# First source numbers turned ahead of the rest, and 34 chunks of a graph layer gathered from x and summed as 32-bit floats

## Chip, core and metric

The kernel runs on one core of a Trainium2 chip. The metric is the device time of one execution in microseconds, median of several runs. TensorE is called PE here, VectorE DVE, ScalarE ACT, GpSimd POOL, SyncE SP.

## The reference, cut to what matters

```python
# x (6250, 128) f32; src, dst, edge_type (200000,) i32, dst sorted; W_rel (65, 128, 128)
seg  = dst * 65 + edge_type
sums = segment_sum(x[src], seg, 6250 * 65).reshape(6250, 65, 128)
cnt  = segment_sum(ones, seg, 6250 * 65).reshape(6250, 65, 1)
agg  = sums / maximum(cnt, 1)
h    = einsum('nri,rio->no', agg, W_rel) + x @ W_root + bias + x @ W_res + b_res
h    = relu((h - mean(h, 0)) * rsqrt(var(h, 0) + 1e-5) * gamma + beta)
out  = layernorm(x + h)
```

Each edge adds the row of its source node to the sum of its target node and edge type. The sums, divided by their counts, are multiplied by the matrix of their type.

## The kernel before

The 200000 edges are cut into 1563 chunks of 128. For each chunk POOL issues an indirect DMA that gathers 128 source rows, one for each partition. DVE writes a matrix of marks (`one_hot`): row e holds a weight at the column of edge e's node and type. PE multiplies the gathered rows by the marks (`aggregate`), so that the sums of up to six nodes by 65 types stand in one of five PSUM banks, and ACT copies the bank to its place in `agg` (`evacuate`). Columns past the sixth node belong to the next chunk and are summed there in a narrow product (`carry_sum`, 66 columns). A chunk's sums need the bank of five chunks before to be copied out; the copy needs `agg_ps`, which PE raises at the end of a chunk.

32 chunks are a group. While the chunks of one group are summed, PE multiplies the group before it by the 65 matrices of `W_rel`, two or three matrices after each chunk (`transform`). The first group has no such work beside it. In its place PE turns x and multiplies it by `W_root + W_res` (`root_transpose`, `root_product`): after chunk 0, 4, 8, ... it turns four tiles, ACT copies them (`root_copy`, behind the copy of that chunk's sums), and after chunk 2, 6, 10, ... PE multiplies them. 128 chunks are a tile: their source and target numbers and types are loaded, compared, counted and turned together.

PE multiplies the gathered rows in the format `float32r`. A row of x is therefore split into two parts, a rounded one (hi) and the rest (lo), and both are multiplied, one after the other, into the same bank. A table `xtab` in DRAM holds both parts of each row, 1024 bytes; ACT and DVE make it from x at the start (`split`), and SP writes it out in five pieces.

The first 18 chunks (`RING`) don't wait for the table. Their rows are gathered from x, 512 bytes each, into the part of `wsb` that later takes the last 18 matrices of `W_rel` (`first_x`); ACT rounds each (`first_rows`), DVE makes the rest (`first_rest`), and PE multiplies the two parts. The later chunks are gathered from `xtab` into a ring of 18 buffers `xg`, and each gather waits until PE is done with the buffer.

SP loads, in this order: the numbers of the first tile (`load_rows(0)`, which waits for POOL's memsets), x, the root matrices, the table's pieces out, the first 47 matrices, the second tile's numbers, then (when the last `first_rest` is done) the last 18 matrices, then a copy of H to DRAM. DVE works on the first tile when all of `load_rows(0)` has landed; it then casts the source numbers, PE turns them, DVE casts them back, and POOL begins to gather.

Lines in the rows below: L515 gathers from x, L525 from the table; L632 own sums, L636 carried sums; L610 root product, L598 root transposes; L667 `transform`; L770 copy of the sums, L780 `root_copy`, L794 `first_rows`; L900 `first_rest`, L1018 `one_hot`; L428 the load of the last matrices.

Of the kernel before, what the change touches and what calls it, by code (L numbers as in the profile page):

```python
# [16 lines left out]
P = 128  # L17
# [6 lines left out]
RING = 18  # L24
NOH = 10
NPS = 6
NRB = 5
HI_AHEAD = 12
LO_AHEAD = 4
# [23 lines left out]
def gnn(nc, x, src, dst, et, w_rel, w_root, bias, w_res, b_res, gamma, beta, out):  # L53
# [53 lines left out]
    def row_loads(t):  # L107
        return 8 + 5 * t if t < NTL - 1 else 8 + 5 * (NTL - 2) + 7

    with ExitStack() as ctx:  # L110
# [75 lines left out]
        WLO = R - RING  # L186
# [51 lines left out]
        w_in = sem("w_in")  # L238
        wroot_in = sem("wroot_in")
# [10 lines left out]
        first_hi = sem("first_hi")  # L250
        first_lo = sem("first_lo")
# [111 lines left out]
        def rows_in_sbuf(c):  # L363
            return xg[c % RING]

# [6 lines left out]
        def _(sp):  # L372
            def load_rows(t):
# [5 lines left out]
                if t == 0:  # L379
                    sp.dma_start(dend[:], dst[E - 1:E].rearrange("(a e) -> a e", a=1).to_broadcast([P, 1])).then_inc(rows_in, 16)  # L380
                if t < NTL - 1:
                    sp.dma_start(srcr[:], rows(src, a, a + n)).then_inc(rows_in, 16)
# [18 lines left out]
            sp.wait_ge(cleared, 3)  # L401
# [11 lines left out]
            for q in range(5):  # L413
# [6 lines left out]
                else:  # L420
# [66 lines left out]
        def _(pool):  # L487
# [26 lines left out]
            for c in range(RING):  # L514
                pool.indirect_dma_start(  # L515
                    out=first_x[:, c, :], out_offset=None, in_=x,
                    in_offset=bass.IndirectOffsetOnAxis(ap=srcT[0][:, c:c + 1], axis=0)).then_inc(gath[c], 16)
            pool.wait_ge(tab_out, 16 * 3)
            pool.wait_ge(tab_rest, 16 * 2)
            for c in range(RING, NCH):  # L520
                t, k = c // TC, c % TC
                if k == 0:
                    pool.wait_ge(colsT_rdy, t + 1)
                pool.wait_ge(agg_ps, c - RING + 2)
                pool.indirect_dma_start(  # L525
                    out=xg[c % RING][:], out_offset=None, in_=xtab.bitcast(F32R),
                    in_offset=bass.IndirectOffsetOnAxis(ap=srcT[t % 2][:, k:k + 1], axis=0)).then_inc(gath[c % RING], 16)
# [17 lines left out]
        def _(pe):  # L545
# [67 lines left out]
            def aggregate(c):  # L613
                o = c % NOH
# [14 lines left out]

                def own_sum(part):  # L630
                    rows = rows_in_sbuf(c)[:, part * F:(part + 1) * F]
                    return nc.tensor.matmul(bank[:, 0:w], rows, onehot[o][:, 0:w], start=(part == 0), stop=(part == 1 and not carried))  # L632

                def carry_sum(part):
                    rows = rows_in_sbuf(c - 1)[:, part * F:(part + 1) * F]
                    return nc.tensor.matmul(bank[:, 0:R + 1], rows, onehot[(c - 1) % NOH][:, W6:W6 + R + 1],  # L636
                                            start=False, stop=(part == 1))

                own_sum(0)
                if carried:  # L640
                    carry_sum(0)
                    own_sum(1)
                    carry_sum(1).then_inc(agg_ps, 1)
                else:
                    own_sum(1).then_inc(agg_ps, 1)
# [5 lines left out]
            def transform(p, lo, hi):  # L651
                if lo == 0:
                    pe.wait_ge(evac, min((p + 1) * GC, NCH))
                    if p == 0:
                        pe.wait_ge(w_in, 32)
# [10 lines left out]
                for r in range(lo, hi):  # L666
                    ins = nc.tensor.matmul(o, wsb[:, r * F:(r + 1) * F], pair_rhs(p, r), start=(r == 0), stop=(r == R - 1))  # L667
# [3 lines left out]
            pe.wait_ge(consts, 7)  # L671
            pe.wait_ge(srcf_rdy, 1)
            nc.tensor.transpose(turn[:, 2 * P:3 * P], srcf[:], ident[:]).then_inc(src_ps, 1)
            sum_matches(0, 0)
# [86 lines left out]
        def _(act):  # L761
# [42 lines left out]
            first_rows(0)  # L804
            first_rows(1)
# [5 lines left out]
            first_rows(2)  # L811
            first_rows(3)
# [5 lines left out]
            for c in range(4, HI_AHEAD):  # L818
                first_rows(c)
            act.wait_ge(tab_out, 16 * 3)  # L820
            offs = ()
            for c in range(NCH):
# [10 lines left out]
                if c + HI_AHEAD < RING:  # L833
                    first_rows(c + HI_AHEAD)
# [48 lines left out]
        def _(dve):  # L883
# [14 lines left out]
            def first_rest(c):  # L898
                dve.wait_ge(first_hi, c + 1)
                nc.vector.scalar_tensor_tensor(out=xg[c][:, F:2 * F], in0=first_x[:, c, :], scalar=1.0,  # L900
                                               in1=xg[c][:, 0:F], op0=ALU.mult, op1=ALU.subtract).then_inc(first_lo, 1)

            def rows_of(t):
# [8 lines left out]
                ins = nc.vector.tensor_copy(srcf[:], srcr[:])  # L912
                if t == 0:
                    ins.then_inc(srcf_rdy, 1)
# [128 lines left out]
            nc.vector.memset(flags[:, NFL:NFL + 1], 0.0)  # L1043
            dve.wait_ge(consts, 7)
# [7 lines left out]
            dve.wait_ge(src_ps, 1)  # L1052
            nc.vector.tensor_copy(srcT[0][:], turn[:, 2 * P:3 * P]).then_inc(src_rdy, 1)  # L1053
# [14 lines left out]
            for c in range(LO_AHEAD):  # L1068
                first_rest(c)
# [222 lines left out]
```

## Time and profile before

| what | value |
|---|---|
| median of 3 runs | 2405.14 us (2402.76 to 2405.75) |
| span of the profiled execution | 2403.0 us, 38063 instructions |
| PE busy | 2051.2 us, 85% of the span |
| POOL busy | 1485.5 us, 62% |
| DVE busy | 1396.7 us, 58% |
| ACT busy | 886.1 us, 37% |
| granted PE clock, mean | 0.935 of full |

The span runs from the first to the last instruction; what lies around it isn't on the page, and the median of the runs is 2.1 us above it. A busy PE is one with a multiplication in flight. The granted clock is a share of 2.4 GHz; its other level, 0.5, is 1.2 GHz.

### The profile page before, as it was taken

The page shows a single profiled execution, that of the slowest core. Times are in us where ns is not written, and L with a number is a line of the kernel's source. Part 1 is how long each engine was busy: PE and PEld are TensorE (multiplying, and loading weights), DVE is VectorE, ACT ScalarE, POOL GpSimd, SP SyncE. Part 2 cuts the span into 40 slices and gives each one's busy share as a digit, 9 for nine tenths or more (in the row PEclk, how much of TensorE's full clock was granted, in tenths as well). Part 3 has the DMA queues.
Part 4 walks back from the last instruction along what each step waited for, and adds up shares of the span by engine and source line. Part 5 has one row for each costly group of instructions (what it writes and reads, how often), then busy time and mean ns, then how long its engine had stood idle before and what let it go on. Part 6 is the DMA issues. An engine that isn't in the chain of part 4 may idle for free.

```text
span 2403.0 us, 38063 instructions
## 1 busy us (share of the span) xinstructions
PE 2051.2 (85%) x13396; PEld 1898.7 (79%) x13396; DVE 1396.7 (58%) x2444; ACT 886.1 (37%) x1651; POOL 1485.5 (62%) x1582
## 2 busy tenths in 40 slices
PE   5798888888888889889888889888988988888987
PEld 3687878878778878877888778777887877778887
DVE  7575565565556556547557457556556555645645
ACT  4333334333333333333333333333333333333333
POOL 6666666666666666666666666666666666666640
PEclk9999989899999989999989989999999989998999
DMA  8643434444443444444343444443343444343433
GB/s 273 162 90 89 96 88 91 94 90 91 94 93 88 90 96 89 90 96 90 88 97 86 91 95 91 91 96 87 89 96 89 90 92 90 88 91 88 91 69 108
DMA packets 244737, 233.86 MB, mean 97 GB/s; under 512 B 27097, under 2 KB 239491, under 8 KB 243907
## 3 DMA queue, kind: packets, MB, share of 16 engines
q0 software_dynamic: 223056, 203.79, 38.1%
q1 hardware_dynamic: 21491, 27.60, 3.7%
q8 instruction: 112, 1.84, 0.3%
q14 instruction: 78, 0.64, 0.1%
HBM read 218.48 MB, written 12.80 MB: 96 GB/s over the span
## 4 chain that ended last, share of the span: by engine, by line
PE 79%; issue 10%; DVE 4%; another core or an unknown queue 3%; ACT 2%; POOL 1%; DMA 1%; ACTq 0%; DVEq 0%; SPq 0%; POOLq 0%
PE tb L667 39%; PE ps L632 29%; PE ps L636 6%; PE tb L560 4%; DVE onehot L1018 2%; ACT agg L770 2%; POOL wsb L515 1%; DVE same L957 1%; DMA wsb<-in_x_dram,srcT 0%; DVE lst L1206 0%; DMA eth<-in_edge_type_dram 0%; PE tb L610 0%; DVE agg L1230 0%; PE tb L580 0%
## 5 line engine op out<-in xcount | busy, mean ns | idle before, releaser
L525 POOL DMA_INDIRECT xg<-xtab,srcT x1545 | 1458.5, 944 | 824.5 <-issue 359.5
L1018 DVE TENSOR_SCALAR onehot<-iota,segT,vT 128x456 fp32r<-128x456 f32 x1563 | 1086.7, 741 | 673.2 <-PE ps L636 423.4
L770 ACT ACTIVATE agg<-ps 128x390 f32 (+1 forms) x1563 | 842.0, 539 | 1454.7 <-PE ps L636 924.2
L667 PE MATMUL tb<-agg,wsb 128*128 128x138 f32 x6370 | 1212.4, 314 | 181.9 <-issue 140.7
L632 PE MATMUL ps<-onehot,xg 128*128 128x390 f32 (+1 forms) x3126 | 1195.2, 447 | 67.1 <-issue 55.9
L667 PEld LDWEIGHTS tb<-agg,wsb 128*128 128x128 f32 x6370 | 921.6, 202 | 219.8 <-issue 170.4
L632 PEld LDWEIGHTS ps<-onehot,xg 128*128 128x128 f32 x3126 | 626.6, 202 | 117.0 <-issue 103.6
L636 PEld LDWEIGHTS ps<-onehot,xg 128*128 128x128 f32 x3028 | 613.8, 203 | 56.8 <-issue 52.8
L636 PE MATMUL ps<-onehot,xg 128*128 128x66 f32 x3028 | 610.5, 202 | 35.9 <-issue 34.2
L957 DVE SCALAR_TENSOR_TENSOR same<-ps,rel 128x1088 bf16<-128x1088 f32 (+3 forms) x96 | 145.5, 1515 | 0.0
L560 PE MATMUL tb<-same,identb 128*128 128x512 bf16 x416 | 114.4, 400 | 26.5 <-DVE same L957 24.9
L1035 DVE SCALAR_TENSOR_TENSOR tmph<-iota,lastg,tb 128x138 f32<-128x138 f32 x49 | 17.6, 359 | 159.7 <-remote 150.8
L560 PEld LDWEIGHTS tb<-same,identb 128*128 128x128 bf16 x416 | 39.7, 100 | 62.2 <-DVE same L957 31.3
L1002 DVE CAST offrow<-tb 1x128 int32<-1x128 f32 x13 | 3.6, 279 | 64.4 <-remote 59.8
L984 DVE COPY vT<-tb 128x128 f32<-128x128 f32 x13 | 3.8, 292 | 58.0 <-remote 46.7
L515 POOL DMA_INDIRECT wsb<-in_x_dram,srcT x18 | 23.1, 1285 | 15.7 <-DVE srcT L1053 10.5
L1040 DVE SCALAR_TENSOR_TENSOR H<-tmph,H 128x138 f32 x49 | 14.9, 305 | 6.4
L755 PE MATMUL ps<-ident,H 128*128 128x128 f32 (+1 forms) x70 | 13.8, 279 | 0.9 <-ACT H L856 0.5
L756 PE MATMUL ps<-agg,ident 128*128 128x128 f32 (+1 forms) x70 | 13.5, 275 | 0.0
L1024 DVE TENSOR_SCALAR H<-tb,cols 128x512 f32<-128x512 f32 (+1 forms) x7 | 7.0, 1005 | 11.1 <-PE tb L610 9.9
L970 DVE RECIPROCAL vrow<-rrow 128x128 f32<-128x128 f32 x13 | 12.3, 945 | 0.0
L755 PEld LDWEIGHTS ps<-ident,H 128*128 128x128 f32 (+1 forms) x70 | 10.6, 191 | 1.6 <-issue 0.9
(133 smaller groups left out, 338.2 us busy)
## 6 DMA issues: line engine op xcount, KB each, us to landing
xg<-xtab,srcT POOLq DMA_INDIRECT x1545
xtab<-agg SPq DMA_DIRECT2D x4, 1536.0 KB
hinit<-H SPq DMA_DIRECT2D x1, 3125.0 KB
agg<-in_x_dram SPq DMA_DIRECT2D x4, 768.0 KB, 7.5
out_dram<-agg SPq DMA_DIRECT2D x6, 448.0 KB, 3.0
dsth<-in_dst_dram SPq DMA_DIRECT2D x23, 64.0 KB
eth<-in_edge_type_dram SPq DMA_DIRECT2D x23, 64.0 KB
srcr<-in_src_dram SPq DMA_DIRECT2D x12, 64.0 KB
```

Of the source, the lines that this page charges most:

```text
L515: pool.indirect_dma_start(out=first_x[:, c, :], out_offset=None, in_=x, in_offset=bass.IndirectOffsetOnAxis(ap=srcT[0][:, c:c + 1], axis=0 ...
L525: pool.indirect_dma_start(out=xg[c % RING][:], out_offset=None, in_=xtab.bitcast(F32R), in_offset=bass.IndirectOffsetOnAxis(ap=srcT[t % 2] ...
L560: ins = nc.tensor.matmul(tally[:].rearrange("p (k e) -> p k e", e=P), identb[:], rows, start=(j == 0 and g == 0 and back == 0), stop=(j == ...
L632: return nc.tensor.matmul(bank[:, 0:w], rows, onehot[o][:, 0:w], start=(part == 0), stop=(part == 1 and not carried))
L636: return nc.tensor.matmul(bank[:, 0:R + 1], rows, onehot[(c - 1) % NOH][:, W6:W6 + R + 1], start=False, stop=(part == 1))
L667: ins = nc.tensor.matmul(o, wsb[:, r * F:(r + 1) * F], pair_rhs(p, r), start=(r == 0), stop=(r == R - 1))
L755: nc.tensor.matmul(rows_ps(b, t)[0:n, :], H[:, i * P:i * P + n], ident[:], start=True, stop=False)
L770: nc.scalar.activation(agg_group(g)[:, :, bass.ds(off, n)], ps[c % NRB][:, 0:n * R].rearrange("f (n r) -> f r n", r=R), ACT.Copy).then_inc ...
L957: nc.vector.scalar_tensor_tensor(out=o, in0=here, scalar=1.0, in1=shifted(lo + j * n + 1, n, EW - lo), op0=ALU.mult, op1=ALU.is_equal).the ...
L1018: nc.vector.tensor_scalar(onehot[o][:].rearrange("p (a b) -> p a b", a=3), iota3[:, :, 0:IW], segT[t % 2][:, k:k + 1], vT[t % 2][:, k:k + ...
L1035: nc.vector.scalar_tensor_tensor(out=tmph[:], in0=iota3[:, 0, 0:WIN], scalar=lastg[:, g:g + 1], in1=tb[g % 2][:, 0:WIN], op0=ALU.is_le, op ...
L1040: nc.vector.scalar_tensor_tensor(out=h, in0=tmph[:], scalar=1.0 / SCALE, in1=h, op0=ALU.mult, op1=ALU.add).then_inc(h_add, 1)
```

## The change

Four things change.

1. The load of the first tile's source numbers is issued first on SP, ahead of the wait for POOL's memsets. DVE casts them, PE turns them and DVE casts them back before anything else of the first tile, so POOL's gathers can start before the targets and types have landed.
2. 34 chunks (`FX`) are gathered from x, into the part of `wsb` of the last 34 matrices. They are no longer split: `first_rows` and `first_rest` are gone. PE multiplies the rows as `float32`, in one product over the marks read as `float32`, and one carried product.
3. The ring of 18 buffers serves chunk 34 and later, so that the first 18 gathers from the table wait for no buffer.
4. 31 matrices, not 47, are loaded first. The load of the other 34 waits until chunk 34 is summed (`agg_ps` 35), and the first `transform` waits for it at matrix 31. The copy of H to DRAM stands behind this wait on SP.

```diff
+FX = 34
-HI_AHEAD = 12
-LO_AHEAD = 4
...
-        WLO = R - RING
+        WLO = R - FX
...
-        def rows_in_sbuf(c):
-            return xg[c % RING]
+        def row_parts(c):
+            return 1 if c < FX else 2
+
+        def rows_in_sbuf(c, part):
+            if c < FX:
+                return first_x[:, c, :]
+            return xg[(c - FX) % RING][:, part * F:(part + 1) * F]
+
+        def marks(c, lo, hi):
+            m = onehot[c % NOH][:, lo:hi]
+            return m.bitcast(F32) if c < FX else m
...
                 if t == 0:
+                    sp.dma_start(srcr[:], rows(src, a, a + n)).then_inc(src_in, 16)
+                    sp.wait_ge(cleared, 3)
                     sp.dma_start(dend[:], dst[E - 1:E].rearrange("(a e) -> a e", a=1).to_broadcast([P, 1])).then_inc(rows_in, 16)
...
-            sp.wait_ge(cleared, 3)
             load_rows(0)
...
-            sp.wait_ge(first_lo, RING)
+            sp.wait_ge(agg_ps, FX + 1)
             sp.dma_start(wsb[:, WLO * F:R * F].rearrange("p (r f) -> p r f", f=F),
-                         w_rel[WLO:R].rearrange("r p f -> p r f")).then_inc(w_in, 16)
+                         w_rel[WLO:R].rearrange("r p f -> p r f")).then_inc(w_late, 16)
...
-            for c in range(RING):
+            for c in range(FX):
                 pool.indirect_dma_start(
                     out=first_x[:, c, :], out_offset=None, in_=x,
-                    in_offset=bass.IndirectOffsetOnAxis(ap=srcT[0][:, c:c + 1], axis=0)).then_inc(gath[c], 16)
+                    in_offset=bass.IndirectOffsetOnAxis(ap=srcT[0][:, c:c + 1], axis=0)).then_inc(first_in[c], 16)
...
-            for c in range(RING, NCH):
-                t, k = c // TC, c % TC
+            for c in range(FX, NCH):
+                t, k, i = c // TC, c % TC, c - FX
...
-                pool.wait_ge(agg_ps, c - RING + 2)
+                if i >= RING:
+                    pool.wait_ge(agg_ps, c - RING + 2)
...
-                if c < RING:
-                    pe.wait_ge(first_lo, c + 1)
+                if c < FX:
+                    pe.wait_ge(first_in[c], 16)
                 else:
-                    pe.wait_ge(gath[c % RING], 16 * (c // RING + 1))
+                    pe.wait_ge(gath[(c - FX) % RING], 16 * ((c - FX) // RING + 1))
...
+                    if p == 0 and r == WLO:
+                        pe.wait_ge(w_late, 16)
...
-            def first_rows(c):
-                act.wait_ge(gath[c], 16)
-                nc.scalar.activation(xg[c][:, 0:F], first_x[:, c, :], ACT.Copy).then_inc(first_hi, 1)
...
-            def first_rest(c):
-                dve.wait_ge(first_hi, c + 1)
-                nc.vector.scalar_tensor_tensor(out=xg[c][:, F:2 * F], in0=first_x[:, c, :], scalar=1.0,
-                                               in1=xg[c][:, 0:F], op0=ALU.mult, op1=ALU.subtract).then_inc(first_lo, 1)
...
+            dve.wait_ge(src_in, 16)
+            nc.vector.tensor_copy(srcf[:], srcr[:]).then_inc(srcf_rdy, 1)
+            dve.wait_ge(src_ps, 1)
+            nc.vector.tensor_copy(srcT[0][:], turn[:, 2 * P:3 * P]).then_inc(src_rdy, 1)
             dve.wait_ge(consts, 7)
...
-            dve.wait_ge(src_ps, 1)
-            nc.vector.tensor_copy(srcT[0][:], turn[:, 2 * P:3 * P]).then_inc(src_rdy, 1)
```

## Rows read from the trace of the kernel before

**Rows 1.** The page's costliest groups: busy us, mean ns, idle before and releaser.
```profile
L525 POOL DMA_INDIRECT xg<-xtab,srcT x1545 | 1458.5, 944 | 824.5 <-issue 359.5
L632 PE MATMUL ps<-onehot,xg 128*128 128x390 f32 (+1 forms) x3126 | 1195.2, 447 | 67.1 <-issue 55.9
L636 PE MATMUL ps<-onehot,xg 128*128 128x66 f32 x3028 | 610.5, 202 | 35.9 <-issue 34.2
```

**Rows 2.** Timeline, start to first gather: start us, duration us, instruction, idle before.
```profile
1.46 0.42 SPq L380 DMA_DIRECT2D dend<-in_dst_dram  x1
1.95 0.41 SPq L382 DMA_DIRECT2D srcr<-in_src_dram  x1
...
4.15 0.52 POOL L511 MEMSET agg<- 128x512 f32 x1
...
11.52 0.16 DVE L909 TENSOR_TENSOR tcol<-dsth,dend 128x1 f32<-128x1 int32 x1 [6.83 <-DMA eth<-in_edge_type_dram]
...
14.64 0.28 DVE L1053 CAST srcT<-tb 128x128 int32<-128x128 f32 x1
...
15.21 1.94 POOL L515 DMA_INDIRECT wsb<-in_x_dram,srcT  x1 [10.54 <-DVE srcT L1053]
```

**Rows 3.** Timeline, gathers from the table on POOL: first, and that of chunk 34.
```profile
45.15 0.95 POOL L525 DMA_INDIRECT xg<-xtab,srcT  x1 [1.63 <-DMA xtab<-agg]
...
67.72 0.94 POOL L525 DMA_INDIRECT xg<-xtab,srcT  x1 [0.30 <-issue]
```

**Rows 4.** Timeline of ACT before its first copy of sums.
```profile
41.65 0.31 ACT L794 ACTIVATE xg<-wsb 128x128 fp32r<-128x128 f32 x1 [3.10 <-DMA wsb<-in_x_dram,srcT]
43.76 0.31 ACT L794 ACTIVATE xg<-wsb 128x128 fp32r<-128x128 f32 x1 [1.80 <-DMA wsb<-in_x_dram,srcT]
44.47 0.50 ACT L770 ACTIVATE agg<-ps 128x390 f32 x1 [0.40 <-issue]
```

**Rows 5.** Timeline of DVE before its first marks.
```profile
37.72 0.89 DVE L900 SCALAR_TENSOR_TENSOR xg<-wsb,xg 128x128 fp32r<-128x128 f32 x4
38.79 0.28 DVE L1002 CAST offrow<-tb 1x128 int32<-1x128 f32 x1 [0.18 <-PE tb L580]
...
39.20 0.72 DVE L1018 TENSOR_SCALAR onehot<-iota,segT,vT 128x456 fp32r<-128x456 f32 x1
```

**Rows 6.** Timeline of PE: four root products' instructions; two parts of one chunk.
```profile
34.35 1.88 PE L610 MATMUL ps<-agg,wsum 128*128 128x512 f32 x4
...
64.22 0.43 PE L632 MATMUL ps<-onehot,xg 128*128 128x390 f32 x1
64.48 0.20 PE L636 MATMUL ps<-onehot,xg 128*128 128x66 f32 x1
64.52 0.42 PE L632 MATMUL ps<-onehot,xg 128*128 128x390 f32 x1
```

**Rows 7.** Timeline of PE in the first group: products and sums it waited for.
```profile
45.71 1.12 PE L610 MATMUL tb<-xT,wsum 128*128 128x512 f32 x2 [2.04 <-ACT xT L780]
...
55.55 1.10 PE L610 MATMUL tb<-xT,wsum 128*128 128x512 f32 x2 [0.94 <-issue]
...
61.81 1.10 PE L610 MATMUL tb<-agg,wsum 128*128 128x512 f32 x2 [2.53 <-ACT agg L780]
...
65.72 1.10 PE L610 MATMUL tb<-xT,wsum 128*128 128x512 f32 x2 [0.18 <-ACT xT L780]
...
74.15 1.81 PE L610 MATMUL tb<-agg,wsum 128*128 128x512 f32 x2 [4.70 <-issue]
...
86.49 0.42 PE L632 MATMUL ps<-onehot,xg 128*128 128x390 f32 x1 [2.09 <-ACT agg L770]
...
87.78 1.07 PE L667 MATMUL tb<-agg,wsb 128*128 128x138 f32 x4 [0.56 <-ACT agg L770]
```

**Rows 8.** Stretches: length, busy us of PE, PEld, DVE, ACT, POOL; PEclk, DMA share, GB/s.
```profile
40.00:45.00 5.00, 3.64 (x14) 3.32 (x14) 5.00 (x12) 1.15 (x4) 2.91 (x3) 0.66 1.04 323
...
60.00:65.00 5.00, 3.19 (x19) 2.74 (x20) 2.40 (x4) 2.71 (x7) 2.82 (x3) 1.00 1.01 235
65.00:70.00 5.00, 4.27 (x26) 3.47 (x25) 4.58 (x8) 1.55 (x5) 3.77 (x4) 1.00 0.46 105
```

**Rows 9.** Timeline of SP's queue: the load of the last 18 matrices.
```profile
55.70 0.72 SPq L428 DMA_DIRECT2D wsb<-in_L_gnn_W_rel_dram  x1
```

More of the change, by code:

```diff
@@ L107, in row_loads @@
     def row_loads(t):
-        return 8 + 5 * t if t < NTL - 1 else 8 + 5 * (NTL - 2) + 7
+        return 7 + 5 * t if t < NTL - 1 else 7 + 5 * (NTL - 2) + 7
     with ExitStack() as ctx:
@@ L238, in gnn @@
         w_in = sem("w_in")
+        w_late = sem("w_late")
         wroot_in = sem("wroot_in")
@@ L249, in gnn @@
         src_rdy = sem("src_rdy")
-        first_hi = sem("first_hi")
-        first_lo = sem("first_lo")
+        src_in = sem("src_in")
+        first_in = [sem(f"first_in{c}") for c in range(FX)]
         rows_rdy = sem("rows_rdy")
@@ L379, in load_rows @@
                 if t == 0:
+                    sp.dma_start(srcr[:], rows(src, a, a + n)).then_inc(src_in, 16)
+                    sp.wait_ge(cleared, 3)
                     sp.dma_start(dend[:], dst[E - 1:E].rearrange("(a e) -> a e", a=1).to_broadcast([P, 1])).then_inc(rows_in, 16)
                 if t < NTL - 1:
-                    sp.dma_start(srcr[:], rows(src, a, a + n)).then_inc(rows_in, 16)
+                    if t >= 1:
+                        sp.dma_start(srcr[:], rows(src, a, a + n)).then_inc(rows_in, 16)
                     for tile, vec in ((dsth, dst), (eth, et)):
@@ L628, in aggregate @@
                 bank = ps[c % NRB]
+                n_own, n_carry = row_parts(c), row_parts(c - 1) if carried else 0
                 def own_sum(part):
-                    rows = rows_in_sbuf(c)[:, part * F:(part + 1) * F]
-                    return nc.tensor.matmul(bank[:, 0:w], rows, onehot[o][:, 0:w], start=(part == 0), stop=(part == 1 and not carried))
+                    return nc.tensor.matmul(bank[:, 0:w], rows_in_sbuf(c, part), marks(c, 0, w), start=(part == 0),
+                                            stop=(part == n_own - 1 and part >= n_carry))
                 def carry_sum(part):
[L635 to L645, printed above, removed]
+                    return nc.tensor.matmul(bank[:, 0:R + 1], rows_in_sbuf(c - 1, part), marks(c - 1, W6, W6 + R + 1),
+                                            start=False, stop=(part == n_carry - 1 and part >= n_own - 1))
+                for part in range(2):
+                    if part < n_own:
+                        ins = own_sum(part)
+                    if part < n_carry:
+                        ins = carry_sum(part)
+                ins.then_inc(agg_ps, 1)
             def pair_rhs(p, r):
@@ L654, in transform @@
                     if p == 0:
-                        pe.wait_ge(w_in, 32)
+                        pe.wait_ge(w_in, 16)
                     if p == 1:
@@ L669, in transform @@
                     ins.then_inc(trans_ps, 1)
-            pe.wait_ge(consts, 7)
+            pe.wait_ge(consts, 2)
             pe.wait_ge(srcf_rdy, 1)
             nc.tensor.transpose(turn[:, 2 * P:3 * P], srcf[:], ident[:]).then_inc(src_ps, 1)
+            pe.wait_ge(consts, 7)
             sum_matches(0, 0)
@@ L803, in _ @@
             root_copy(1)
-            first_rows(0)
-            first_rows(1)
             root_copy(2)
@@ L810, in _ @@
             root_copy(3)
-            first_rows(2)
-            first_rows(3)
             root_copy(4)
@@ L817, in _ @@
             root_up(5)
-            for c in range(4, HI_AHEAD):
-                first_rows(c)
             act.wait_ge(tab_out, 16 * 3)
@@ L911, in rows_of @@
                 b_at = step(nc.vector.tensor_copy(tc(T_B), dsth[:, HALO:HALO + 1]))
-                ins = nc.vector.tensor_copy(srcf[:], srcr[:])
-                if t == 0:
-                    ins.then_inc(srcf_rdy, 1)
+                if t >= 1:
+                    nc.vector.tensor_copy(srcf[:], srcr[:])
                 nc.vector.scalar_tensor_tensor(out=low[:], in0=dsth[:, HALO + 1:EW + 1], scalar=1.0, in1=d, op0=ALU.mult, op1=ALU.is_lt)
@@ L1067, in _ @@
             columns_of(0)
-            for c in range(LO_AHEAD):
-                first_rest(c)
             offsets_of(0)
@@ L1075, in _ @@
                 one_hot(c)
-                if c + LO_AHEAD < RING:
-                    first_rest(c + LO_AHEAD)
                 if 6 <= c < 6 + 4 * (NROOT - UP) and c % 4 == 2:
```

7 lines of the change are left out of this document (2 added, 5 removed).

## The prediction, made before the change was run

> **What bounds the kernel now.** I read the page first, then the timeline of each engine up to 90 us, because the change touches nothing later. On the page PE is busiest, and over the whole span POOL's gathers run 944 ns each, with 824.5 us of waiting between 1545 of them [rows 1]. A gather and its 0.30 us of issue make 1.24 us; 1563 chunks in 2403 us make 1.54 us a chunk. So POOL has slack, it waits for buffers that PE gives back, and the loop goes at the pace of the ring between PE and ACT: sums, copy of the sums, the bank free again. A start that is earlier by some time should therefore end the kernel earlier by about that time. The sum below is only about when chunk 34 and the first transform begin, at 86.5 and 87.8 us [rows 7].
>
> The timeline of the start shows three stages. DVE idles until the types have landed at 11.5 us; from there its chain sets the first marks at 39.2 us [rows 2, 5]. The first copy of sums on ACT begins at 44.47 us, though PE had begun chunk 0 at 40.0: ACT stood in two conversions whose gathers had not landed, 3.10 and 1.80 us [rows 4]. Then 34 chunks pass in 42 us. Are they bound by gathers? No: chunk 34's gather is issued at 67.72 us, 18.8 us before PE sums it [rows 3, 7]. In that stage PE waits for ACT: before the root products 2.04, 0.94, 2.53, 0.18 and 4.70 us, and at the end of the group 2.09 and 0.56 us [rows 7].
>
> **The change part by part.**
>
> *Earlier source numbers.* The source load leaves the line ahead of the targets and types, which go out 1.95 - 1.46 = 0.49 us earlier or so [rows 2], if their time to land stays. The two casts leave DVE's chain; the later one holds it for 0.28 us at most, the earlier one is of the same kind, and by the starts of their neighbours they cost about 0.3 us together. The gathers begin when POOL's memsets end, near 4.7 us, not at 15.2 [rows 2]: 10 us earlier. That gain by itself reaches nobody but ACT, below, since gathers don't bound the 34 chunks. First marks: -0.8 us. The extra gathers before 15 us could hold back the types' load; bound: 0 to -0.8.
>
> *Conversions removed.* Of 18 on DVE, four stand ahead of the first marks (0.89 us), but there DVE then waits for PE until 38.79, so they cost nothing [rows 5]. On ACT, the first copy is freed from the two late gathers: it could begin right behind chunk 0, near 41, so up to -3.5 us. What is late next is PE itself: chunks 1 and 2, which stand ahead of the first root product (45.71), now take longer, and in this stretch the granted clock is 0.66 on average, part of it at 1.2 GHz [rows 8]. With chunk 0 at 39.2, and chunk 0, four transposes and chunks 1 and 2 at 1.2 GHz (1.3 + 0.8 + 2 x 1.7 us), that product would start at 44.7; at 2.4 GHz at about 42.1. Both steps together: -1.0 to -3.6 us; I take -1.5, near the slow end, because of the clock's row.
>
> *Arithmetic.* Before, a part of a chunk takes 64.52 - 64.22 = 0.30 us, own and carried product, so a chunk 0.59 us. A product of 32-bit floats is two instructions on PE: the four at 34.35 are two root products of 512 columns, and advance by (1.88 - 0.59) / 3 = 0.43 us, the last one alone being 0.59 [rows 6]. By columns, 390 give 0.33 us twice. The carried one has 66 columns; its instructions can't advance faster than the weights load, about 0.11 us each by what 128-column ones need, 0.43 x 128 / 512. Together 0.87 us, against 0.59: +0.29 us a chunk (rounded up), 9.9 us over 34 chunks at full clock. How much reaches the path? Chunks 1 and 2 of each turn of four run while ACT copies, and the waits of rows 7 hide them where they are over 0.58 us; where the wait is 0.18 or none (two turns more), they show: 0.4 + 1.2 us. Chunks 3 and 4 of a turn stand ahead of the next copy and show in full, seven turns by 0.58 = 4.1 us. The seven chunks at the group's end are hidden by 2.09 + 0.56 us and a smaller wait. Sum +5.7; bounds 0 and +9.9, more where the clock is halved.
>
> The Trainium skill says the same in another way (FP8 and Floating Point Precision, TensorE Precision Notes): a true 32-bit product is four passes through the array, where the reduced one is a single pass. By that rule the change trades two passes over 390 columns for four, an estimate of 0.33 us a chunk and 11 us in all, so 1.2 us more than by the rows, and it speaks against the change.
>
> *Waits that shrink.* The waits of 2.53, 4.70 and 2.09 us are longer than two chunks. What ACT's copies waited for there isn't fully named in the profile. If it ends at a fixed time, a PE that arrives later simply waits less, and up to 1.95 + 4.12 + 1.5 = 7.6 us come back; if it scales with PE's work, nothing does. I take half, -4.
>
> *Later weights.* The last 18 matrices, 1.18 MB, were issued at 55.70 and the DMA engines stay full until 65 [rows 8, 9]: 9.3 us. So 34 matrices take some 18 us. They are issued when chunk 34 is summed and needed at matrix 31 of 65, 14 chunks later, 21 us at 1.5 us a chunk: hidden, with 3 us to spare. The copy of H to DRAM behind it is needed only by chunk 70. Behind them on SP are loads that are needed at chunk 164. Cost 0; bound +6.
>
> *The ring.* Gathers of chunk 34 and later are issued from the end of 34 gathers at 1.24 to 1.6 us each, about 52 us, not 67.72 [rows 3]. They were ahead before and are further ahead after: 0. PE's new waits are on gathers that landed long before; queued behind it would be all of PE.
>
> Sum: -1.5 + 5.7 - 4 = +0.2 us on a span of 2403.0. The runs' median stands 2.1 us above this span, so 2405.
>
> **Rivals.** What a measurement here can tell from no change is about 0.2%, 4.8 us.
>
> *Faster, the waits vanish.* The first copy comes 3.5 us earlier, the unexplained waits give all 7.6 us back, and the arithmetic shows only in chunks 3 and 4: -3.5 + 4.1 - 7.6 = -7, 2398. For it: the waits are longer than any instruction that they wait for, and one less engine stands in each chunk. Against it: nothing says that they end at a fixed time. Chance 0.28.
>
> *Slower, the arithmetic shows in full.* One mechanism: 34 chunks of 32-bit products on a PE that stands on the path in this stage. It decides from about 6.3 us on the path, since 1.5 us are won at the start. All 9.9 us, with no wait shrinking, give -1.5 + 9.9 = +8.4, 2413. For it: the root products' turn goes PE, ACT, PE, with little room. Against: 10 us of waits in rows 7. Chance 0.20.
>
> *Slower, the weights come late.* If 34 matrices need 27 us under the gathers' and H's traffic, PE stands 6 us at matrix 31: 2411. For it: the DMA engines are full in 40 to 65 us [rows 8]. Against: between 65 and 70 they are half free. Chance 0.06.
>
> *Not what it says.* If marks and rows read as floats were multiplied in one pass, PE would save 0.3 us a chunk, and the start be 5 us shorter: 2399. Against it: rows 6 show two instructions for each float product. Chance 0.02.
>
> **How the numbers follow.** No change that can be told: 0.44, around 2405, 2401 to 2409 for itself. Faster 0.28 + 0.02 = 0.30, slower 0.20 + 0.06 = 0.26. The range takes in most of both sides, 2397 to 2413; beyond each end I leave about one in ten.
>
> **What would show it.** POOL's first gather near 5 us; first marks near 38.4; ACT's first copy near 41 to 42, with no conversions ahead of it. On PE, own sums of the first 34 chunks as two instructions 0.33 us apart, a chunk 0.87 us at full clock. No wait at matrix 31. The first transform between 81 and 96 us, near 88. Per chunk after that the same pace. The prediction is wrong if the pace after chunk 34 differs, if the types land later because of the early gathers, or if the waits before the root products come back at another size.

## The result, and the profile after

The changed kernel is slower: 2414.83 us median (2413.59 to 2415.87) against 2403.95 for the kernel before (2400.01 to 2405.75), ratio 1.0049 with the interval 1.0035 to 1.0064. Forecast were 2405 us and 2397 to 2413. The span of the profiled execution is 2411.8 us, 8.8 more than before.

The page of the changed kernel, groups of instructions as in [rows 1]: busy us, mean ns, idle before and releaser. L537 gathers from the table, L644 are the own sums, with `wsb` as source for the first 34 chunks.

```profile
L537 POOL DMA_INDIRECT xg<-xtab,srcT x1529 | 1440.8, 942 | 847.5 <-issue 348.9
...
L644 PE MATMUL ps<-onehot,xg 128*128 128x390 f32 x3058 | 1168.0, 447 | 63.3 <-issue 56.6
...
L644 PE MATMUL ps<-onehot,wsb 128*128 128x390 f32 (+1 forms) x68 | 31.6, 551 | 1.3 <-issue 1.3
```

A gather and a later chunk cost what they cost before [rows 1]; only the start differs. The timelines of DVE and POOL, which answer to [rows 2, 3, 5]:

```profile
3.56 0.29 DVE L1043 CAST srcT<-tb 128x128 int32<-128x128 f32 x1 [0.63 <-PE tb L686]
...
12.15 0.16 DVE L906 TENSOR_TENSOR tcol<-dsth,dend 128x1 f32<-128x1 int32 x1 [7.47 <-DMA eth<-in_edge_type_dram]
...
40.35 4.66 DVE L1014 TENSOR_SCALAR onehot<-iota,segT,vT 128x456 fp32r<-128x456 f32 x7
```

```profile
4.83 1.16 POOL L526 DMA_INDIRECT wsb<-in_x_dram,srcT  x1 [0.17 <-issue]
6.30 0.95 POOL L526 DMA_INDIRECT wsb<-in_x_dram,srcT  x1 [0.30 <-issue]
...
73.03 0.94 POOL L537 DMA_INDIRECT xg<-xtab,srcT  x1 [0.30 <-issue]
111.45 1.75 POOL L537 DMA_INDIRECT xg<-xtab,srcT  x1 [37.48 <-PE ps L648]
```

The source numbers are turned at 3.56 us and the gathers begin at 4.83, not at 15.21, as meant. But the types land later (12.15 against 11.52), and the first marks come later, too (40.35 against 39.20). And POOL issues 52 gathers, 34 from x and 18 from the table, one behind the other until 73.97 us, and then stands 37.48 us. Next the timeline of ACT in that stretch, which answers to [rows 4], and that of PE, which answers to [rows 6, 7]:

```profile
42.90 0.50 ACT L784 ACTIVATE agg<-ps 128x390 f32 x1 [4.27 <-PE ps L644]
...
57.58 0.50 ACT L784 ACTIVATE agg<-ps 128x390 f32 x1 [9.34 <-remote]
67.41 0.50 ACT L784 ACTIVATE agg<-ps 128x390 f32 x1 [9.33 <-remote]
76.43 0.60 ACT L794 ACTIVATE agg<-tb 128x512 f32<-128x512 f32 x1 [8.53 <-remote]
79.34 0.50 ACT L784 ACTIVATE agg<-ps 128x390 f32 x1 [2.31 <-remote]
80.01 0.50 ACT L784 ACTIVATE agg<-ps 128x390 f32 x1 [0.17 <-ACT agg L784]
```

```profile
41.18 1.60 PE L644 MATMUL ps<-onehot,wsb 128*128 128x390 f32 x2 [1.28 <-issue]
...
45.73 1.07 PE L622 MATMUL tb<-xT,wsum 128*128 128x512 f32 x2
...
47.47 0.87 PE L644 MATMUL ps<-onehot,wsb 128*128 128x390 f32 x2
...
50.33 0.33 PE L648 MATMUL ps<-onehot,wsb 128*128 128x66 f32 x2
77.17 2.04 PE L622 MATMUL tb<-agg,wsum 128*128 128x512 f32 x2 [26.51 <-ACT agg L794]
...
109.37 0.43 PE L644 MATMUL ps<-onehot,xg 128*128 128x390 f32 x1
...
110.04 0.63 PE L680 MATMUL tb<-agg,wsb 128*128 128x138 f32 x4
```

Here the time goes. The first copy on ACT comes earlier than before (42.90 against 44.47). PE has summed chunk 6 by 50.66 us and then stands 26.51 us, because the root product needs a copy by ACT. ACT has nothing to do either: it waits for the reports that PE's sums are done, and these come to it one in 9.8 us (57.58, 67.41), though by PE's rows the sums of chunks 3 to 6 ended between 47.6 and 50.7. POOL's last gather ends at 73.97 us; from 79.34 on ACT copies one sum behind the other (79.34, 80.01). Chunk 34 begins at 109.37 us, not at 86.49, and the first transform at 110.04, not at 87.78.

The trace also keeps the times at which semaphores rise. The semaphore of the finished sums (`agg_ps`) rises at 57.48 and 67.30 us, 0.10 us ahead of these two copies. So ACT sees the report at once; the report itself is late. Of PE, DVE and ACT, only PE's reports are late: of the rises that the trace keeps between 16 and 74 us, the 33 by DVE and ACT come within 0.02 us of the end of an instruction that makes them.

The windows of the same kernel, as in [rows 8]:

```profile
45.00:50.00 5.00, 5.00 (x24) 3.29 (x23) 0.21 (x2) 1.13 (x2) 3.78 (x5) 1.00 0.92 256
50.00:55.00 5.00, 0.66 (x4) 0.38 (x2) 3.41 (x5) 0.00 (x0) 3.78 (x5) 0.99 0.62 155
55.00:60.00 5.00, 0.00 (x0) 0.00 (x0) 0.00 (x0) 0.50 (x1) 3.78 (x5) 0.50 0.47 103
...
85.00:90.00 5.00, 5.00 (x24) 3.28 (x23) 3.62 (x5) 2.69 (x6) 0.00 (x0) 1.00 0.00 0
```

From 55 to 60 us POOL gathers at its full pace, PE and DVE stand, and ACT makes one copy. From 85 to 90 POOL is silent, and PE has no gap at all. The clock did not start the gap: from 50 to 55 us PE has stopped, and the granted clock is still 0.99 on the mean; it is at 0.50 only behind that.

Of the 22.9 us at chunk 34, a part comes back. By the ends of the chunks' sums on PE, worked out from the trace, chunk 48 ends 17.5 us later than before (125.3 against 107.8): chunks 34 to 48 take 15.1 us, not 20.6, since 18 gathers lie ready. Chunk 128 is 14.7 us late (240.9 against 226.2), the last one 8.8 (2355.6 against 2346.8). The 5.9 us between these two spread over 1434 chunks and are about the spread of the runs of one kernel (5.7 us); they are not explained.

### The profile page after: what moved, and what is told of

Its sections match the earlier page's. It is cut to its first block, busy times and chain, and to the rows that moved or that the text cites. A ratio compares the mean times of both kernels' runs of the same rounds, so it can differ in the third digit from the quotient of the medians.

```text
span 2411.8 us, 38027 instructions
## 1 busy us (share of the span) xinstructions
PE 2052.3 (85%) x13396; PEld 1898.8 (79%) x13396; DVE 1393.8 (58%) x2426; ACT 881.1 (37%) x1633; POOL 1481.4 (61%) x1582
## 4 chain that ended last, share of the span: by engine, by line
PE 79%; issue 9%; DVE 4%; another core or an unknown queue 4%; ACT 2%; DMA 0%; ACTq 0%; SPq 0%; DVEq 0%; POOL 0%; POOLq 0%
PE tb L680 38%; PE ps L644 29%; PE ps L648 6%; PE tb L572 4%; DVE onehot L1014 2%; ACT agg L784 2%; DVE same L953 1%; PE ps L769 0%; PE ps L770 0%; PE tb L622 0%; DMA eth<-in_edge_type_dram 0%; DVE agg L896 0%; PE tb L592 0%; PE tb L590 0%
## 5 line engine op out<-in xcount | busy, mean ns | idle before, releaser
L537 POOL DMA_INDIRECT xg<-xtab,srcT x1529 | 1440.8, 942 | 847.5 <-issue 348.9
L644 PE MATMUL ps<-onehot,xg 128*128 128x390 f32 x3058 | 1168.0, 447 | 63.3 <-issue 56.6
L644 PEld LDWEIGHTS ps<-onehot,xg 128*128 128x128 f32 x3058 | 613.5, 202 | 105.5 <-issue 90.8
L648 PEld LDWEIGHTS ps<-onehot,xg 128*128 128x128 f32 x2962 | 601.5, 203 | 44.9 <-issue 40.8
L648 PE MATMUL ps<-onehot,xg 128*128 128x66 f32 x2962 | 595.9, 201 | 26.4 <-issue 25.0
L1031 DVE SCALAR_TENSOR_TENSOR tmph<-iota,lastg,tb 128x138 f32<-128x138 f32 x49 | 17.5, 358 | 141.7 <-remote 129.2
L526 POOL DMA_INDIRECT wsb<-in_x_dram,srcT x34 | 36.7, 1079 | 10.2 <-issue 10.2
L644 PE MATMUL ps<-onehot,wsb 128*128 128x390 f32 (+1 forms) x68 | 31.6, 551 | 1.3 <-issue 1.3
L622 PE MATMUL tb<-agg,wsum 128*128 128x512 f32 x6 | 4.2, 788 | 26.5 <-ACT agg L794 26.5
L648 PEld LDWEIGHTS ps<-onehot,wsb 128*128 128x128 f32 x66 | 13.2, 200 | 9.9 <-issue 2.2
```

Source lines behind the costliest of these rows:

```text
L526: pool.indirect_dma_start(out=first_x[:, c, :], out_offset=None, in_=x, in_offset=bass.IndirectOffsetOnAxis(ap=srcT[0][:, c:c + 1], axis=0 ...
L537: pool.indirect_dma_start(out=xg[i % RING][:], out_offset=None, in_=xtab.bitcast(F32R), in_offset=bass.IndirectOffsetOnAxis(ap=srcT[t % 2] ...
L644: return nc.tensor.matmul(bank[:, 0:w], rows_in_sbuf(c, part), marks(c, 0, w), start=(part == 0), stop=(part == n_own - 1 and part >= n_ca ...
L648: return nc.tensor.matmul(bank[:, 0:R + 1], rows_in_sbuf(c - 1, part), marks(c - 1, W6, W6 + R + 1), start=False, stop=(part == n_carry - ...
L1031: nc.vector.scalar_tensor_tensor(out=tmph[:], in0=iota3[:, 0, 0:WIN], scalar=lastg[:, g:g + 1], in1=tb[g % 2][:, 0:WIN], op0=ALU.is_le, op ...
```

## The experiments

The experiments ran on other chips than the result, where the kernel before took 2438 to 2440 us. Compare the ratios to it, therefore, not the times. "Chunk 34 done" and the like are the ends of that chunk's sums on PE, worked out from the trace.

**The theory** was that POOL's gathers, when they follow each other without a pause, hold up the reports by which the other engines learn that PE is done. The rivals: the longer products in floats, the bytes that the gathers move, and POOL being busy with anything.

**The changed kernel again**, on those chips: 

> The changed kernel itself, on the chip of the experiments. If the ratio carries over from the chip of the result: 1.0035 to 1.0064 of the kernel before, and a gap on PE between chunks 4 and 8 that ends when POOL's 52 gathers do, near 75 to 80 us.

2451.15 us, ratio 1.005 (1.0036 to 1.0065): the same loss. Its timeline of PE has the same gap, 36.5 us between the ends of chunks 4 and 8 (47.4 and 83.9):

```profile
78.53 2.04 PE L622 MATMUL tb<-agg,wsum 128*128 128x512 f32 x2 [28.96 <-ACT agg L794]
```

**A pause before the gathers from the table.** Only this line is added to the changed kernel:

```diff
             pool.wait_ge(tab_rest, 16 * 2)
+            pool.wait_ge(agg_ps, 20)
```

> The changed kernel, with one wait added on POOL: before its first gather from the table it waits until 20 chunks are summed. Theory A (as long as POOL issues gathers back to back, the ends of PE's sums reach ACT and DVE late, some 9.8 us apart in the changed kernel; PE stands idle from 50.7 to 77.1 us for this): POOL's gathers from x end near 51.6 us and it then stands still, so PE goes on near 54 to 58 us and not at 77, and the kernel takes 2392 to 2400 us, about 20 us less than the changed one. Theory B (the 32-bit products themselves, or PE's halved clock, make the gap): the gap stays to about 77 us and the time stays at 2413 to 2416 us, or grows by the gathers that now start late.

2443.46 us, ratio 1.0018 (1.0009 to 1.0028): two thirds of the loss are gone, some 8 us where about 20 were expected. Two windows of it, with POOL silent and with its 18 gathers in a row:

```profile
60.00:65.00 5.00, 5.00 (x27) 3.42 (x26) 3.87 (x6) 2.68 (x6) 0.00 (x0) 1.00 0.04 12
...
95.00:100.00 5.00, 0.00 (x0) 0.00 (x0) 0.34 (x1) 0.26 (x1) 0.94 (x1) 0.50 0.24 55
```

While POOL is silent, four chunks and a root product pass each 4.76 us (chunk 4 done at 55.2, chunk 24 at 79.0). When the 18 gathers run (74.1 to 96 us), PE stands again, 13.0 us in three pieces: chunk 31 is done at 87.8, chunk 34 at 103.5. So the gap goes with the gathers. The start was a surprise: chunk 0 was done at 49.1 us, against 42.8, with the same code up to there; the reports that DVE needs in its chain came late (below).

**The old bound on POOL's lead.** Every gather from chunk 18 on waits for PE as it did before:

```diff
             for c in range(FX):
+                if c >= 18:
+                    pool.wait_ge(agg_ps, c - 16)
...
-                if i >= RING:
-                    pool.wait_ge(agg_ps, c - RING + 2)
+                pool.wait_ge(agg_ps, c - RING + 2)
```

> The changed kernel, with the old bound on how far POOL runs ahead put back: a gather from x waits from chunk 18 on until the chunk 17 before it is summed, and every gather from the table waits as it did in the kernel before. No buffer needs this. Theory A (POOL that never waits holds PE's ends back): the gap of 26 us on PE shrinks to waits of 1 to 5 us as in the kernel before, and the time is 2395 to 2405 us. Theory B (32-bit products or the clock): the gap stays, 2413 to 2416 us.

2435.59 us, ratio 0.9987 (0.9977 to 0.9998). All of the loss is gone with the bound alone, and no long gap is left: PE's longest wait between 45 and 95 us is 2.89 us, and chunk 34 is done at 91.4. In its timeline of DVE two reports from PE come late, one while POOL issues its first 18 gathers (to 28.5 us) and one just behind them; by PE's rows the products that they report had ended by 23.51 us:

```profile
27.55 1.57 DVE L954 SCALAR_TENSOR_TENSOR same<-rel 128x1344 bf16<-128x1344 f16 x1 [3.23 <-remote]
...
30.38 1.63 DVE L954 SCALAR_TENSOR_TENSOR same<-rel 128x1408 bf16<-128x1408 f16 x1 [1.26 <-remote]
```

**A quiet chain at the start as well**: the same, and gather 9 waits until DVE's chain is through.

```diff
             for c in range(FX):
+                if c == 9:
+                    pool.wait_ge(rows_rdy, 1)
```

> The throttled kernel with one more wait on POOL: nine gathers from x are issued early, the tenth waits until the counts of the first tile are done (near 37 us), the rest follow with the old bound on the lead. Theory A (POOL's issuing delays what PE reports, so it also delayed the compare, sum and count chain of DVE and PE between 20 and 37 us in the throttled kernel, whose first sums were done only at 47 us): DVE's chain has no wait of 3 us for PE, the first chunk is summed near 41 us, and the kernel takes 3 to 6 us less than the throttled one: 0.996 to 0.998 of the kernel before. Theory B (late first sums come from the loads): first chunk near 45 to 47 us as with the throttle, ratio 0.998 to 1.000.

2437.61 us, ratio 0.999 (0.998 to 0.9999): no better. Chunk 0 is done at 41.9 us instead of 47.2, but the gathers that stood back run in a row from 36.5 to 50 us, PE stands 5.32 us at 49.5, and chunk 34 is done at 93.3. The burst was moved, not taken away.

**The earlier source numbers alone**, with the 18 split chunks of the kernel before:

```diff
+                    sp.dma_start(srcr[:], rows(src, a, a + n)).then_inc(src_in, 16)
+                    sp.wait_ge(cleared, 3)
...
+            dve.wait_ge(src_in, 16)
+            nc.vector.tensor_copy(srcf[:], srcr[:]).then_inc(srcf_rdy, 1)
```

> The kernel before with the first part of the change alone: the first tile's source numbers loaded and turned first, 18 chunks gathered, split and summed as before. Theory A: POOL's 18 gathers end near 30 us, before PE's first chunk, and the gathers from the table wait for buffers as before, so nothing holds PE's ends back more than before: 2400 to 2404 us, 0 to 4 less than before, by the first copy of sums that no longer waits for late gathers. Theory C (the early gathers are the harm, by the load of types that lands 0.6 us later and by traffic): 2406 us or more.

2438.79 us, ratio 1.0003 (0.9993 to 1.0014): it neither gains nor loses. Chunk 0 is done at 41.8 us, chunk 34 at 87.1; the gathers from the table still wait for buffers.

**18 chunks from x, not 34**, all else as in the changed kernel:

```diff
-FX = 34
+FX = 18
```

> The changed kernel with 18 chunks gathered from x and summed as 32-bit floats, not 34. POOL's gathers from x end near 28 us, it then waits for the table until about 45 us, and issues 18 gathers back to back from there to about 67 us without waiting for PE. Theory A: PE goes well from 41 to about 45 us, then the gap comes, and it ends near 67 to 70 us, some 7 us sooner than in the changed kernel: 2400 to 2410 us. Theory B (32-bit products): the gap or loss scales with the chunks, 18 of 34, so about half of the 11 us are lost: 2408 to 2410 us, and no gap that ends with POOL's burst.

2444.97 us, ratio 1.0035 (1.0022 to 1.0048). With 18 chunks in floats the loss stays: the 18 gathers from the table still wait for nothing but the table, run from 44.2 to 66.3 us, and PE stands 14.67 us. The number of chunks in floats is not what costs.

**A burst without any floats**: the earlier source numbers alone, the 18 split chunks, and a pause and then a burst by hand:

```diff
             pool.wait_ge(tab_rest, 16 * 2)
+            pool.wait_ge(agg_ps, 17)
```

> The kernel before with the early source numbers and a pause on POOL: the first gather from the table waits until 17 chunks are summed, so PE sums 17 split chunks while POOL stands still. It shows what four chunks and their root product take without late reports when the rows are split, beside 4.76 us with 32-bit floats (24 chunks of the paused kernel, 55.2 to 79.0 us). The arithmetic as costed says 3.6 to 4.2 us for four chunks, so a difference of 0.6 to 1.2 us for four. Then PE waits some 3 us for chunk 18's rows, and the gathers that were put off are missed later: 1.002 to 1.008 of the kernel before. If the root turn between PE and ACT and not the arithmetic sets the 4.76 us, four chunks take 4.6 to 4.8 us here too.

2451.8 us, ratio 1.0042 (1.0029 to 1.0055). ACT's timeline in the burst, and PE's row behind it:

```profile
74.41 0.50 ACT L775 ACTIVATE agg<-ps 128x390 f32 x1 [3.74 <-issue]
87.06 0.50 ACT L775 ACTIVATE agg<-ps 128x390 f32 x1 [12.16 <-remote]
```

```profile
90.95 0.77 PE L614 MATMUL tb<-xT,wsum 128*128 128x128 f32 x2 [18.22 <-ACT xT L785]
```

With split rows and two products in `float32r` the gap is there too. The time is no measure of the gap alone, since the pause puts gathers off as well: PE waits 2.67 us for rows at 58 us. Before the gap, with POOL silent, chunks 4 to 12 take 7.3 us; with POOL gathering beside them they took 12.5 in the run with the earlier source numbers alone (47.0 to 59.5). So the waits before the root products [rows 7] go with POOL's gathers, as the gap does.

**Thin rows**: the paused kernel, with 64 bytes a row in the 18 gathers of the burst instead of 1024, taken from other rows of the table, into cleared buffers; the sums of those 18 chunks are therefore not the reference's. The count of gathers and of rows is the same.

```diff
+                w = 2 * F if i >= RING else 16
...
-                    out=xg[i % RING][:], out_offset=None, in_=xtab.bitcast(F32R),
+                    out=xg[i % RING][:, 0:w], out_offset=None, in_=xtab.bitcast(F32R) if i >= RING else thin_tab,
```

> The paused kernel, but the 18 gathers of POOL's burst fetch 64 bytes a row in place of 1024 (from other rows, so the sums of 18 chunks are not the reference's), with the same number of instructions, rows and descriptors. If it is the issuing of gathers that delays PE's reports: the gap near chunk 31 to 34 stays at 12 to 17 us. If it is the bytes that the gathers write into SBUF: the gap falls under 4 us, and the kernel is some 10 us faster than the paused one.

2443.45 us in its one run. A window of it in the burst:

```profile
95.00:100.00 5.00, 0.00 (x0) 0.00 (x0) 0.00 (x0) 0.00 (x0) 1.89 (x2) 0.50 0.13 5
```

The DMA engines move 5 GB/s, their share is 0.13, and PE stands about as long as with full rows (12.0 us in three pieces; chunk 31 done at 89.8, chunk 34 at 104.5). Bytes are not the cause.

**Busy without gathers**: the paused kernel, with 54 memsets on POOL, 13.8 us, in the pause.

```diff
             pool.wait_ge(tab_rest, 16 * 2)
+            for s in range(3 * RING):
+                if s >= RING:
+                    pool.wait_ge(thin_rdy, s - RING + 1)
+                nc.gpsimd.memset(xg[s % RING][:].bitcast(F32), 0.0).then_inc(thin_rdy, 1)
+            pool.wait_ge(thin_rdy, 3 * RING)
+            pool.wait_ge(agg_ps, 20)
```

> The paused kernel with 54 memsets on POOL (of buffers that are overwritten later) ahead of the pause, near 52 to 72 us, while PE sums chunks 2 to 18. If any work on POOL delays PE's reports: waits of several us on PE in this stretch. If only the gathers do: four chunks and their root product go on at 4.76 us, as in the paused kernel.

2444.97 us in its one run. POOL's memsets, ACT's timeline at their start, and two windows, one with memsets and one with gathers:

```profile
52.05 13.79 POOL L535 MEMSET xg<- 128x256 f32 x54
```

```profile
54.78 0.50 ACT L791 ACTIVATE agg<-ps 128x390 f32 x1 [7.30 <-remote]
55.45 0.50 ACT L791 ACTIVATE agg<-ps 128x390 f32 x1 [0.17 <-ACT agg L791]
```

```profile
60.00:65.00 5.00, 5.00 (x21) 3.35 (x21) 2.29 (x4) 2.50 (x5) 5.00 (x21) 0.81 0.01 2
...
90.00:95.00 5.00, 2.18 (x4) 1.17 (x4) 2.95 (x6) 0.15 (x1) 3.78 (x5) 0.50 0.46 105
```

The last gather of the first 34 ends at 52.05; the reports that ACT had waited 7.30 us for come by 54.78, with POOL full of memsets. From 60 to 65 us POOL is busy all the time and so is PE. From 90 to 95, with gathers, PE stands for more than half. POOL's being busy is not the cause; its gathers are.

**Gathers spread out.** If the theory holds, the changed kernel must win once its 18 free gathers are tied to PE's progress, each 19 to 30 chunks before its use:

```diff
-                if i >= RING:
-                    pool.wait_ge(agg_ps, c - RING + 2)
+                pool.wait_ge(agg_ps, c - RING + 2 if i >= RING else 4 + 5 * i // 3)
```

> The changed kernel with the first 18 gathers from the table spread out: gather number i of them waits until 4 + 5i/3 chunks are summed, so POOL issues one gather in some two chunks and stands still between. Later gathers wait for buffers as before. Theory A (only gathers issued back to back hold PE's reports for long): no gap after POOL's gathers from x end near 51 us; chunks 8 to 33 take 1.19 to 1.3 us each, and the kernel takes 0.996 to 0.999 of the kernel before. If a single gather delays reports as much as a burst does: waits of 3 us and more again and again, ratio 1.000 to 1.004.

2428.63 us, ratio 0.9959 (0.9946 to 0.9972): faster than both kernels, by one changed line. A window of it:

```profile
70.00:75.00 5.00, 5.00 (x24) 3.30 (x23) 3.85 (x6) 2.71 (x6) 2.14 (x3) 1.00 0.28 64
```

POOL gathers in 2.14 of the 5 us, not in 3.78, and PE has no gap there. One of 5.71 us is left at 50 us, while the first 34 gathers still run in a row. Chunk 34 is done at 88.8 and chunk 48 at 103.9, against 87.1 and 108.4 with the earlier source numbers alone.

**The same with 26 chunks from x**:

```diff
-FX = 34
+FX = 26
...
+                pool.wait_ge(agg_ps, c - RING + 2 if i >= RING else 2 + 4 * i // 3)
```

> The same with 26 chunks gathered from x, not 34: POOL's first run of gathers ends near 41 us, when PE starts, and 8 chunks fewer pay for 32-bit floats; the 18 table gathers wait for 2 + 4i/3 chunks. Theory A: no wait of 8 us on PE between chunks 3 and 7, which the gathers up to 51 us cost the kernels with 34; ratio 0.994 to 0.998, below the spread of 34. If the end of the first run doesn't matter: the same as the spread of 34, less some 2 us of arithmetic.

2431.37 us, ratio 0.9967 (0.9955 to 0.998). Chunks 0 to 34 pass in 34.9 us (50.1 to 85.0), less than with 34 chunks from x (45.8), but the start was late again, and the kernel is no faster than that one, as had been expected. DVE's timeline:

```profile
29.75 1.56 DVE L952 SCALAR_TENSOR_TENSOR same<-rel 128x1344 bf16<-128x1344 f16 x1 [5.36 <-remote]
```

**The start spread out too**: 26 chunks, and gathers 9 to 24 each wait for a step of DVE's chain.

```diff
             for c in range(FX):
+                if 9 <= c < 9 + 2 * NCMP:
+                    pool.wait_ge(cmp_used, (c - 9) // 2 + 1)
```

> The kernel with 26 chunks from x and spread table gathers, with POOL also held in the first tile's chain: gathers 9 to 24 from x go two at a time, each pair when PE has reported one more of the eight compare sums. In the kernel without this, DVE waited 5.36, 1.28 and 1.03 us for those reports and the first chunk was summed only at 50.1 us. Theory A: DVE's waits for PE fall to 2 us or less in total, the first chunk is summed near 41 to 43 us, chunk 34 near 76 to 79 us, and the kernel takes 0.992 to 0.995 of the kernel before. If reports are late whenever any gather is near: first chunk near 45 us or later, ratio 0.995 to 0.997.

2427.09 us, ratio 0.9953 (0.9938 to 0.9968), the best median; its interval overlaps that of the spread kernel with 34 chunks. DVE's chain has no wait for a report in it:

```profile
24.03 3.08 DVE L954 SCALAR_TENSOR_TENSOR same<-rel 128x1344 bf16<-128x1344 f16 x2
27.04 1.75 DVE L897 SCALAR_TENSOR_TENSOR agg<-agg 128x1536 fp32r<-128x1536 f32 x1
28.71 1.68 DVE L954 SCALAR_TENSOR_TENSOR same<-rel 128x1472 bf16<-128x1472 f16 x1
```

First marks are at 39.57 us, and chunk 34 is done at 79.8.

## Why the prediction was wrong

The failed step is **The ring**, priced at 0 because gathers "were ahead before and are further ahead after". In that step gathers that run far ahead cost nobody anything. The runs show that gathers issued without a pause delay the reports of PE's finished sums, and that a bound on POOL's lead keeps the delay short. The wait for a buffer, which the change took from 18 gathers, was such a bound: by the code a late report stops POOL too, and in the runs the reports come once POOL has stopped. Without that wait nothing stopped POOL for 69 us. Price, from the rows: +26.5 us of gap on PE. Giving the bound back removes the loss (0.9987); a burst made by hand in a kernel with split rows brings the gap back (18.22 us); spreading the 18 gathers turns the loss to a gain (0.9959).

The balance of the other terms, from the end of chunk 0 to that of chunk 34: 46.4 us before (40.8 to 87.2), 67.4 after (42.8 to 110.2), +21.0. The gap gives +26.5; PE's waits in this stretch of the kernel before, 13.3 us in sum (those of [rows 7] but the last, and one of 0.86), are gone: -13.3; so the remaining +7.8 is longer work of PE. With the +2.0 by which chunk 0 ends later, that makes the 23.0 us at chunk 34.

- *Earlier source numbers*, -0.8: wrong in sign and small. The types landed 0.63 us later, not 0.49 earlier, and the first marks came 1.15 us later. The bound "0 to -0.8" had left out a loss. The early gathers are not shown to be what held the types back. On SP's queue (the kernel before, then the changed one):

```profile
3.06 1.15 SPq L389 DMA_DIRECT2D dsth<-in_dst_dram  x1
4.26 0.28 SPq L385 DMA_DIRECT2D eth<-in_edge_type_dram  x1
```

```profile
2.51 2.17 SPq L401 DMA_DIRECT2D dsth<-in_dst_dram  x1
4.72 0.28 SPq L397 DMA_DIRECT2D eth<-in_edge_type_dram  x1
```

A load of targets goes out 0.55 us earlier, but its issue takes 2.17 us, not 1.15, so the types' loads go out 0.46 later, and that before POOL's first gather at 4.83. Why that issue took longer is not shown. The earlier gathers can cost more in another way: in three of the eleven runs whose first 18 or more gathers go in a row, DVE's chain waited 4 us and more for reports and chunk 0 was done at 47.2 to 50.1 us, in the other eight at 41.1 to 43.0.

- *Conversions removed*: the step itself came true, the gain did not. ACT's first copy began at 42.90 us with no conversion ahead of it, 1.6 earlier than before (41 to 42 was forecast). But the -1.5 of the sum, both steps together, was worked out on the start of the first root product, and that began at 45.73 us, against 45.71 before: 0. Chunk 0, put at 39.2 in the working, began at 41.18, because the marks came late.
- *Arithmetic*: the price was right, 0.28 to 0.29 us a chunk. With POOL silent, four chunks and a root product take 4.76 us in floats and 3.65 split (7.3 us for two such turns), 0.28 a chunk, 9.4 us for 34. What was mis-sized is how much is on the path: +5.7 was taken, and with the waits gone nearly all of it is, +7.8 by the balance. The rest can be the clock (an estimate): by the records of the granted clock in the trace PE worked about 9.7 us of this stretch at the lower level, 1.2 GHz, before, and 6.8 after, which is some 1.5 us in favour of the changed kernel, if work at that level takes twice the time, as it does in the trace (1.61 us for two instructions of 390 columns at 80.63 us, 0.87 at 83.55). The Trainium skill's rule of four passes for a true 32-bit product (FP8 and Floating Point Precision, TensorE Precision Notes), by which an estimate of 11 us was made, agrees in kind: the difference to the split rows is 0.28 us a chunk, not 0.33.
- *Waits that shrink*, -4: the question left open there, what ACT's copies waited for, is answered as far as the runs go. They waited for late reports, and with POOL silent PE has no such wait (chunks 4 to 24 of the paused kernel). In the changed kernel all 13.3 us of waits are gone, not half, but the gap of 26.5 took their place.
- *Later weights*, 0: right. The load goes out at 110.29 us, and PE shows no wait above 0.66 us until 130.
- The rivals: none of them was this mechanism. "The waits vanish" named the right place for a gain, and the spread kernels are that case; "the arithmetic shows in full" ended on the right side, for another reason, and so doesn't count as right.

Of the signs named beforehand as proof against the forecast, two came: the pace after chunk 34 differs (1.08 us a chunk up to 48, against 1.47), and the waits before the root products came back at another size. The third came by half: the types land later, but most of that (0.46 of 0.63 us) was there before the first gather.

What stays open: by which way a gather of POOL delays a report of PE. The trace shows the modelled end of a product, the late rise of PE's semaphore, and the start of the copy 0.10 us behind the rise; so the delay lies between the product and the rise. The Trainium skill (Perfetto Trace Analysis, Tensor Engine Instruction) says that a product's end in the trace is estimated, and that its report follows when PSUM has acknowledged the writes; so it could also be that the products themselves ended late. The runs tell only that it is the gathers, and not their bytes, that do it; whether POOL's issuing or the work of the DMA engines on the 128 rows of each gather does, was not tried. Why the start is late in some executions and not in others was not tried either.

## What to carry to other kernels

A wait that looks idle may be what keeps one engine from crowding another out: before a wait for a free buffer is taken away, ask what the engine does with its freedom, and look at the stretches of the old trace in which it does that already. Where POOL gathers far ahead of engines that wait for PE, tie the gathers to the consumer's progress, evenly, and not only to free buffers. When an engine waits for a "remote" releaser whose work had long ended, put the windows of all engines side by side, and try the suspect silent.

## What was not expected of the hardware

- While POOL issues indirect gathers one behind the other (0.94 us each, 0.30 between them), the report of a finished sum on PE reaches ACT up to 29.6 us after the product's end in the trace; ACT's copies then come 9.8 us apart. With POOL silent, or in memsets, a copy starts 0.12 us after the product's end.
- In the same stretch the reports of DVE and ACT were not late: they rose within 0.02 us of the end of an instruction (33 recorded between 16 and 74 us).
- It is no matter of bytes: with 64 bytes a row and 5 GB/s chunks 31 to 34 take 14.7 us, with 1024 bytes a row and up to 107 GB/s 15.7.
- Late reports need not cost time. In the first group PE's root products wait for ACT: PE has no gap with POOL gathering in 2.14 of 5 us (70 to 75 us of the spread kernel), and it stands with 3.78 of 5 (55 to 60 us of the changed one). In the kernel before from 90 to 95 us POOL gathers as densely, and ACT's copies start 2.9 to 4.8 us behind the sums that end there, but PE, which has transforms beside the sums there, has no gap:

```profile
90.00:95.00 5.00, 5.00 (x35) 5.00 (x35) 3.02 (x5) 1.74 (x4) 3.78 (x5) 0.85 1.19 286
```

- Over the whole of either kernel, too, ACT's copy starts 3.5 us on the mean behind the modelled end of its sum; the least is 0.12.
- Trainium Architecture — The Big Picture, a page of the Trainium skill, says in its section What this means for kernel authors: "A matmul on TensorE doesn't block a copy on VectorE unless you put a semaphore between them." Semaphores stand between the engines that wait here, so these runs don't contradict the sentence. But PE stands for 26.5 us in a ring of semaphores with ACT, none of them raised by POOL, because of what POOL does: by the measurement a semaphore's rise can be held up by an engine that has no part in it.
